# Routed attention groups: gates applied per token, keys projected by rows and transposed, per-group sums added on VectorE

**Profile.** The page is one execution under the profiler, slowest core; times in us unless marked ns, Lnnn a source line. Parts: engine busy times, 40 slices in busy tenths (PEclk is TensorE's granted clock), DMA queues, the critical chain, the costliest instruction groups (busy, mean ns, idle before and its releaser), DMA issues. The chain is left out here.

```text
span 296.6 us, 5251 instructions; the slowest of 8 cores (293.3 to 296.6 us)
## 1 busy us (share of the span) xinstructions
PE 277.6 (94%) x1966; PEld 208.9 (70%) x1966; DVE 185.5 (63%) x435; ACT 160.1 (54%) x384; POOL 128.1 (43%) x96
## 2 busy tenths in 40 slices
PE   8999899999997999999988997997999999999993
PEld 6645544444455788869866875897979998998872
DVE  2248978884416598534794157666788366758662
ACT  3453846777834312344756152547863795683820
POOL 4126448700001007700558265362679389764300
PEclk9999999999999999999979979999999999999998
DMA  6991230000007900000000049042000000000002
GB/s 187 260 291 43 104 123 22 1 3 1 2 0 205 297 33 2 0 0 2 0 1 2 0 141 257 33 141 71 2 0 2 3 1 0 2 0 2 1 0 73
DMA packets 5577, 17.12 MB, mean 58 GB/s; under 512 B 544, under 2 KB 2336, under 8 KB 5168
## 3 DMA queue, kind: packets, MB, share of 16 engines
q1 hardware_dynamic: 5120, 13.64, 15.6%
q0 software_dynamic: 432, 3.15, 2.9%
HBM read 16.23 MB, written 0.52 MB: 56 GB/s over the span
## 5 line engine op out<-in xcount | busy, mean ns | idle before, releaser
L1102 DVE TENSOR_REDUCE mtok<-ps 128x1 f32<-128x512 f32 x64 | 40.1, 683 | 8.4 <-PE ps L652 8.2
L441 ACT ACTIVATE p_t<-ps 128x1024 f32<-128x1024 f32 x32 | 31.2, 1021 | 9.3 <-PE ps L678 9.1
L1633 ACT ACTIVATE p<-ps,fneg 128x129 f32<-128x129 f32 x64 | 22.6, 375 | 7.5 <-DVE fneg L2070 7.5
L652 PE MATMUL ps<-stack_k,stack_q 64*128 64x512 f32 x64 | 23.0, 441 | 1.3 <-DVE mtok L1102 1.0
L1554 POOL TENSOR_TENSOR p<-p,frec 128x1032 f32<-128x1032 f32 x7 | 13.4, 1912 | 24.6 <-DVE frec L2078 24.6
L691 PE MATMUL ps<-p_t,va 128*32 128x256 f32 x256 | 19.0, 388 | 0.0
L1543 POOL TENSOR_TENSOR w_lo<-raw_second,w_hi 128x1024 fp32r<-128x1024 f32 x6 | 14.3, 2406 | 10.7 <-ACT w_hi L1581 10.7
L652 PEld LDWEIGHTS ps<-stack_k,stack_q 64*128 64x128 f32 x64 | 9.7, 184 | 12.4 <-issue 9.2
L2020 DVE SCALAR_TENSOR_TENSOR not_after<-ps,logits,mask_b 128x512 bf16<-128x512 f32 (+3 forms) x32 | 15.5, 541 | 4.7 <-PE ps L1728 4.7
L1751 PE MATMUL ps<-xg_hi,w_hi 128*128 128x256 f32 (+1 forms) x64 | 18.3, 286 | 0.1
L329 POOL TENSOR_TENSOR small<-small 128x4 f32<-128x4 f32 x2 | 2.1, 1040 | 36.7 <-DVE small L1272 36.7
(11 more groups left out here) (323 smaller groups left out, 820.0 us busy)
## 6 DMA issues: line engine op xcount, KB each, us to landing
mlp_raw<-in_wm POOLq DMA_DIRECT2D x3, 1024.0 KB, 6.4
raw_first<-in_ws SPq DMA_DIRECT2D x6, 512.0 KB, 5.7
raw_second<-in_ws SPq DMA_DIRECT2D x6, 512.0 KB, 4.2
wall<-in_wc SPq DMA_DIRECT2D x1, 2312.0 KB, 14.6
wa<-in_wa SPq DMA_DIRECT2D x2, 512.0 KB, 7.4
wb_raw<-in_wb SPq DMA_DIRECT2D x1, 896.0 KB, 12.5
x<-in_x SPq DMA_DIRECT2D x1, 512.0 KB, 3.8
out<-x SPq DMA_DIRECT2D x4, 128.0 KB, 2.8
```

Of the source, the lines that this page charges most:

```text
L441: act.activation(p_t[:, step % 2, 2 * b:2 * b + 2, :], halves(bank(exp_banks(h), 2)), ACT.Exp, scale=0.25)\
L652: pe.matmul(bank(score_bank(u)), stack_q[rows, pair, c * P:(c + 1) * P], stack_k[rows, pair, :], start=True, stop=True).then_inc(s["s_ps"], 1)
L1102: dve.tensor_reduce(mtok[:, c, column:column + 1], bank(score_bank(u)), AX, ALU.max).then_inc(s["smax"], 1)
L1633: act.activation(p[:, u // 2, h, :], bank(2 * (u % 2) + a // 2)[:, (a % 2) * S1:(a % 2 + 1) * S1], ACT.Exp, bias=fneg[:, c:c + 1], accum_o ...
```

**Timings so far.**

| | us |
|---|---|
| median of 3 runs | 299.58 (299.32 to 300.49) |
| the profiled execution | 298.37 |
| its span on the slowest core | 296.6 (cores: 293.3 to 296.6) |
| TensorE busy | 277.6 (94%) |
| VectorE busy | 185.5 (63%) |
| ScalarE busy | 160.1 (54%) |
| GpSimd busy | 128.1 (43%) |

**Task.**

```python
def _L0_ffn_ref(x, w_qr, w_kvr, w_q, w_kv, w_out, null_kv, null_token):
    NQ, NK, H, DH = (256, 128, 8, 64)            # g = 4 groups, n = 512 tokens, d = 256
    q_logits = jnp.einsum('bnd,gd->bgn', x, w_qr)
    q_top, q_idx = jax.lax.top_k(q_logits, NQ)
    q_scores = jax.nn.sigmoid(q_top)[..., None]
    queries = x[bidx, q_idx]
    kv_logits = jnp.einsum('bnd,gd->bgn', x, w_kvr)
    kv_top, kv_idx = jax.lax.top_k(kv_logits, NK)
    kv_scores = jax.nn.sigmoid(kv_top)[:, :, None, :, None]
    key_values = x[bidx, kv_idx]
    q = jnp.einsum('bgnd,ged->bgne', queries, w_q)
    kv = jnp.einsum('bgnd,ged->bgne', key_values, w_kv)
    k, v = jnp.split(kv, 2, axis=-1)
...
    v = v * kv_scores
...
    attn = jax.nn.softmax(jnp.einsum('bghid,bghjd->bghij', q, k) * DH ** (-0.5), axis=-1)
    o = jnp.einsum('bghij,bghjd->bghid', attn, v)
...
    o = jnp.einsum('bgne,gde->bgnd', o, w_out)
    o = o * q_scores
    summed = jnp.zeros_like(x).at[b2, flat_idx].add(flat_o)
    counts = jnp.zeros((b, n), x.dtype).at[b2, flat_idx].add(1.0)[..., None]
    meaned = summed / jnp.clip(counts, 1e-05)
    return jnp.where(counts > 0, meaned, null_token)
```

**Patch.** Five things are changed together in the routed stage.

- Query gates: before, each group gathered the sigmoid gates of its 256 query places by matmul and multiplied the outputs by them on the way out of PSUM. Now the gate stays with the token: `gate` = sigmoid / count, per token and group, is applied when a group's scattered sum is added to `x1`. Only the gates of the 128 keys are still gathered.
- Sums: each group's scatter is a sum of its own, added to `x1` by VectorE (`added`), instead of one accumulation over four groups; the last group's goes to banks 2 and 3.
- Keys: projected by rows (tokens on partitions, 512 features in one row) with the gathered tokens as the stationary side, copied to SBUF by ScalarE (`key_rows`) and transposed by TensorE (`key_columns`) into bank 4.
- Order on TensorE: the place row moves from behind the value projection to before the null rows, and the key transposes stand between the two sets of probability transposes.
- Order on ScalarE: the three weight copies of group `n + 2` all come after the high keys; before, the first came ahead of them.

```diff
--- before.py
+++ after.py
@@ -1416,7 +1416,7 @@
         row_sum = sb("row_sum", [P, R, NT])
         place = sb("place", [P, R, NT])
         sig = sb("sigmoids", [P, NT, R])
-        sg = sb("sg", [P, NT, 2, G, 2], F32R)
+        sg = sb("sg", [P, NT, G, 2], F32R)
 
         w_raw = (t["raw_first"], sb("raw_second", [P, WS_N]))
         w_hi = sb("w_hi", [P, 2, WS_N], F32R)
@@ -1450,6 +1450,8 @@
         frec = sb("frec", [P, 16])
         seen = sb("seen", [P, G, NT])
         cnt = sb("cnt", [P, 4, NT])
+        gate = sb("token_gate", [P, NT, G])
+        k_tok = sb("k_tok", [P, E])
 
         def const(name):
             if name in CR:
@@ -1484,7 +1486,7 @@
             "hot", "xg_ps", "xg_ready", "score_ps", "score_ready", "q_ps", "k_ps", "v_ps", "qT_ready",
             "kT_ready", "v_ready", "s_ps", "fneg_ready", "exp_done", "frec_link", "p_ready",
             "pT_ps", "pT_ready", "pn_columns", "pn_ps", "pn_high", "pn_ready", "o_ps", "oT_ready", "oT_lo", "wo_hi", "wo_lo", "out_ps", "oq_hi", "oq_lo",
-            "hot_t", "sum_ps", "fin")}
+            "hot_t", "sum_ps", "fin", "added", "kt_ps", "kt_ready")}
         for name in ("nvw_steps", "stored", "raw00", "raw01", "raw02", "wall_loaded", "null_low"):
             s[name] = t[name]
 
@@ -1492,6 +1494,9 @@
 
             if value > 0:
                 eng.wait_ge(s[name], value)
+
+        def sum_bank(n, k):
+            return (2 if n == G - 1 else 6) + k // 2
 
         def row_of(m):
 
@@ -1589,6 +1594,10 @@
                         r = slice(64 * hh, 64 * hh + 64)
                         act.activation(part[r, :, hh, NK:S1], null_key[r, n, :].bitcast(F32), ACT.Copy)
 
+            def key_rows(n):
+                act.wait_ge(s["kt_ps"], n + 1)
+                act.activation(k_tok[:, :], bank(4), ACT.Copy).then_inc(s["kt_ready"], 1)
+
             def high_keys(n):
                 act.wait_ge(s["k_ps"], n + 1)
                 for hh in range(2):
@@ -1620,7 +1629,7 @@
                 act.wait_ge(s["score_ready"], n + 1)
                 act.wait_ge(s["v_ps"], n + 1)
                 need(act, "o_ps", (n - 1) * 2)
-                act.activation(v[:, n % 2, :], bank(4), ACT.Copy, scale=score[:, n % 2, 2:3])\
+                act.activation(v[:, n % 2, :], bank(4), ACT.Copy, scale=score[:, n % 2, 0:1])\
                     .then_inc(s["v_ready"], 1)
 
             def exps(n, u):
@@ -1636,10 +1645,9 @@
                                    accum_out=fden[:, c:c + 1]).then_inc(s["exp_done"], 1)
 
             def outputs(n, c):
-                need(act, "sum_ps", n)
+                need(act, "sum_ps", 2 * n)
                 act.wait_ge(s["out_ps"], n * 2 + c + 1)
-                act.activation(oq_hi[:, c, :], bank(5 - c)[:, 0:D], ACT.Copy,
-                               scale=score[:, n % 2, c:c + 1]).then_inc(s["oq_hi"], 1)
+                act.activation(oq_hi[:, c, :], bank(5 - c)[:, 0:D], ACT.Copy).then_inc(s["oq_hi"], 1)
 
             act.activation(sig[:, :, :], logits[:, :, :], ACT.Tanh, scale=0.5).then_inc(s["gates_act"], 1)
             high_weights(0)
@@ -1651,12 +1659,13 @@
             null_keys(0)
             gathered(0, 0)
             act.wait_ge(s["gates_dve"], 1)
-            act.activation(sg[:, :, :, :, 0], sig[:, :, :].rearrange("p t (c g) -> p t c g", c=2), ACT.Copy)\
+            act.activation(sg[:, :, :, 0], sig[:, :, G:R], ACT.Copy)\
                 .then_inc(s["gates_act"], 1)
             gathered(0, 1)
             high_weights(1, [0])
             queries(0, 0)
             queries(0, 1)
+            key_rows(0)
             high_weights(1, [1])
             high_keys(0)
             high_weights(1, [2])
@@ -1683,12 +1692,11 @@
                 if more:
                     queries(n + 1, 1)
                     null_keys(n + 1)
+                    key_rows(n + 1)
                     output_weights(n)
-                    if n + 2 < G:
-                        high_weights(n + 2, [0])
                     high_keys(n + 1)
                     if n + 2 < G:
-                        high_weights(n + 2, [1, 2])
+                        high_weights(n + 2)
                 else:
                     outputs(n - 1, 1)
 
@@ -1788,21 +1796,22 @@
             def key_proj(n):
                 pe.wait_ge(s["qT_ready"], n * 2 + 1)
                 pe.wait_ge(s["w_lo"], 3 * n + 2)
+                parts(bank(4), [x for d in range(ND) for x in three(
+                    (xg_hi[:, d, NQ:W2], xg_lo[:, d, NQ:W2]),
+                    (ws(w_hi, n, "wk")[:, d, :], ws(w_lo, n, "wk")[:, d, :]))]).then_inc(s["kt_ps"], 1)
+
+            def key_columns(n):
+                pe.wait_ge(s["kt_ready"], n + 1)
                 for e in range(NE):
-                    es = slice(e * P, (e + 1) * P)
-                    last = parts(bank(4)[:, e * NK:(e + 1) * NK],
-                                 [x for d in range(ND) for x in three(
-                                     (ws(w_hi, n, "wk")[:, d, es], ws(w_lo, n, "wk")[:, d, es]),
-                                     (xg_hi[:, d, NQ:W2], xg_lo[:, d, NQ:W2]))])
+                    last = pe.transpose(bank(4)[:, e * NK:(e + 1) * NK], k_tok[:, e * P:(e + 1) * P], ident)
                 last.then_inc(s["k_ps"], 1)
 
-            def route_scores(n, c):
+            def route_scores(n):
                 pe.wait_ge(s["qT_ready"], n * 2 + 2)
                 for k in range(NT):
-                    last = pe.matmul(bank(5)[:, 256 + 2 * c:258 + 2 * c], hot[:, k, c * P:(c + 1) * P],
-                                     sg[:, k, c // 2, n, :], start=(k == 0), stop=(k == NT - 1))
-                if c == 2:
-                    last.then_inc(s["score_ps"], 1)
+                    last = pe.matmul(bank(5)[:, 256:258], hot[:, k, NQ:W2],
+                                     sg[:, k, n, :], start=(k == 0), stop=(k == NT - 1))
+                last.then_inc(s["score_ps"], 1)
 
             def value_proj(n):
                 pe.wait_ge(s["kT_ready"], n * 2 + 2)
@@ -1887,17 +1896,21 @@
                 if n == 0:
 
                     pe.wait_ge(s["place"], R)
+                if n == G - 1:
+                    pe.wait_ge(s["pT_ready"], n * 4 + 4)
+                elif 0 in tiles:
+                    need(pe, "added", n * NT)
                 pe.wait_ge(s["hot_t"], n * 2 + 2)
                 for c in tiles:
                     pe.wait_ge(s["oq_lo"], n * 2 + c + 1)
                     for k in range(NT):
                         for part in (oq_hi, oq_lo):
-                            last = pe.matmul(bank(6 + k // 2)[:, (k % 2) * D:(k % 2 + 1) * D],
+                            last = pe.matmul(bank(sum_bank(n, k))[:, (k % 2) * D:(k % 2 + 1) * D],
                                              hot_t[:, c, k * P:(k + 1) * P], part[:, c, :],
-                                             start=(n == 0 and c == 0 and k % 2 == 0 and part is oq_hi),
-                                             stop=(n == G - 1 and c == 1 and k % 2 == 1 and part is oq_lo),
+                                             start=(c == 0 and k % 2 == 0 and part is oq_hi),
+                                             stop=(c == 1 and k % 2 == 1 and part is oq_lo),
                                              skip_group_check=True)
-                        if c == 1 and (k == NT - 1 or (n == G - 1 and k == NT // 2 - 1)):
+                        if c == 1 and k % 2:
 
                             last.then_inc(s["sum_ps"], 1)
 
@@ -1933,8 +1946,8 @@
             pe.wait_ge(s["compared"], NT * EARLY_RANKS)
             keep_warm(3, 1)
             pe.wait_ge(s["gates_dve"], 2)
-            for c in range(3):
-                route_scores(0, c)
+            route_scores(0)
+            key_columns(0)
             logit_row(4)
             value_proj(0)
             for n in range(G):
@@ -1986,13 +1999,13 @@
                 if n == 0:
                     earlier_sums(5)
                     logit_row(6)
+                route_scores(n + 1)
+                place_row(n)
                 null_to_rows(n)
-                for c in range(3):
-                    route_scores(n + 1, c)
-                    if c < 2:
-                        to_keys(n, 1, c)
+                to_keys(n, 1, 0)
+                key_columns(n + 1)
+                to_keys(n, 1, 1)
                 value_proj(n + 1)
-                place_row(n)
                 weigh(n)
                 if n == 0:
                     earlier_sums(6)
@@ -2030,7 +2043,7 @@
 
             def one_hot_back(n):
                 dve.wait_ge(s["place_ps"], n + 1)
-                need(dve, "sum_ps", n)
+                need(dve, "sum_ps", 2 * n)
                 for c in range(2):
                     dve.tensor_scalar(hot_t[:, c, :], bank(0), const("part")[:, c:c + 1], None,
                                       ALU.is_equal).then_inc(s["hot_t"], 1)
@@ -2043,6 +2056,7 @@
                 dve.tensor_scalar(cnt[:, 3, :], cnt[:, 0, :], 0.0, None, ALU.is_equal)
```

(35 more changed lines are left out.)

**Effect.** The edit cost 1.5% of the run time.

The kernel with the change took 303.72 us (303.59 to 304.83, 4 runs), the one before 299.77 us (299.32 to 300.49, 4 runs): slower, ratio 1.0153 with a 95% interval of 1.0127 to 1.018. That is 3.95 us between the medians and 4.6 us by the ratio.

The account below looks back on a forecast made before the run. TensorE, hardly ever waiting, was to lose its saving to new waits on the keys' and ScalarE chains: +0.3 + 2.6 + 1.2 + 0.6 + 0.2 = +4.9 us, slack perhaps returning 0.7; predicted 303.8 us, range 300.0 to 306.5.

Parts of the forecast that it names:

- The saving: TensorE, routed stage: wide key matmuls and two gate sets fewer, less added key transposes, net 1.6 us a group, 6.5 in four.
- The keys' chain: Key projection to value projection: keys' columns about 0.9 us later, TensorE idle about 2 us, +0.6 us in group 2.
- the first keys: The first keys were forecast to add 0.3 us.
- The ScalarE chain: Null columns' copy behind three copies delays compare, back one-hot and next scores: +2.6 us in group 0, +1.2 in group 1.
- The adds fit idle time: VectorE: adds other than the sums added at the tail fit its idle time, so no term in the sum.
- The tail: End of the kernel: the sums added there cost 0.2 us.
- some slack: Allowance against the summed +4.9 us: slack may take back 0.7 us.

**Why the prediction was right.**

**The main cause.** The change made the kernel about 4 us slower because it made two things come later that TensorE waits for, directly or through another engine: the keys' columns, and behind them in ScalarE's queue the null columns' copy. TensorE had hardly waited before; the change saved work there and got idle time in its place: over the four groups it was busy 3.3 us less and idle 7.8 us more. With all its operations kept, but the key transposes moved ahead of the null rows and the probability transposes, and the weight copies moved behind the null columns' copy, the kernel took 299.5 us instead of 303.72, against 299.77 before the change.

In what follows a stretch runs from one group's first scores to the next group's, the last one to TensorE's end; there are four, and they took 92.84 us before and 97.28 after.

**The saving was sized right, and none of it reached the end.** The forecast was 1.6 us of TensorE time a group, from fewer and wider key matmuls and one gate set instead of three. Measured in group 1: key projection 2.71 to 1.47 us, gates from three sets of 0.44 to one of 0.45, transposes +0.44: 4.03 to 2.36, 1.7 us saved. TensorE's busy time in that group's stretch fell by 1.02 us only, in part because the matmuls just ahead of the new waits are counted to their ends. 24 matmuls in 2.71 us are 0.113 us each for 128 columns that stream, and transposes of 128 columns take 0.11 us each; the query projection's matmuls of 256 columns start 0.12 us apart, so the short ones are not paced by the columns that stream. The Trainium skill, page "TensorE: Matmul & The Clock Gate", section "LDWEIGHTS (loading the stationary operand)", gives P / 1.2 ns for the load of P stationary columns; by it a load of 128 columns would take an estimated 107 ns, and the trace's spacing of 0.113 us agrees (the record of one load lasts longer, 0.19 us, but the loads overlap).

**The keys' chain: right, with the wait a little too big.** The forecast had the keys' columns 0.9 us later, because their transposes stand behind gates, place row, null rows and half of the probabilities on TensorE, and about 2 us of idle TensorE ahead of the value projection, for +0.6 us in group 2 and +0.3 us for the first keys. Measured: counted from the start of the key projection, the columns end at 3.73 us instead of 2.71; TensorE waits 1.69 us for the low keys (VectorE's low half, the last step of the chain); group 2 is 0.68 us longer, and the time ahead of group 0 0.21 us. With the keys alone put back to columns, all the rest as changed, the four stretches took 92.88 us instead of 97.28 and the kernel 299.56 and 299.84 us: the late keys are worth 4.4 us in the order in which the change has them. The two effects are not independent, since the null columns' copy waits behind the high keys: moving only the transposes earlier gave 301.87 us, 2.0 us less over the stretches.

**The ScalarE chain: right in size, with group 1 by a partly different path.** The forecast was that three weight copies behind later keys would hold back the null columns' copy, and with it VectorE's compare, the back one-hot and the next scores: +2.6 us in group 0 and +1.2 in group 1. Measured +2.65 and +1.27 (on three of the eight cores about 1 us of the first lies ahead of the stretch instead). In group 0 after the change each step starts as the one before ends. Before the change it did not quite: VectorE read the null columns at 218.55, 0.84 us after their copy had ended, because it was still copying transposed probabilities:

```profile
217.36 1.28 DVE L2102 COPY pT<-ps 128x512 f32<-128x512 f32 x2
...
218.55 0.46 DVE L2108 SCALAR_TENSOR_TENSOR pnT<-pn_hi,co,ps 32x256 fp32r<-32x256 f32 x1
```

In group 1 TensorE's waits were 1.69 us for the low keys and 0.53 us for ScalarE's copy of the values, which also stands behind the null columns' copy; the one-hot, which the forecast named, was ready 0.03 us after TensorE's own work. With only the weight copies moved behind the null columns' copy, groups 0 and 1 got 1.2 and 0.8 us shorter and group 2 stayed as it was (302.04 us in all), so with the weight copies out of the way more than half of the +2.65 us was still there, from the later keys. And with keys by columns, where only the place of one weight copy differed, it still cost 0.97 and 0.57 us.

**The adds fit idle time: right.** In the kernel with the key projection and ScalarE's order as before, and gates, separate sums and 16 adds as changed, the stretches summed to 91.33 us against 92.84 before the change. Four adds take 1.6 us; in group 1 they end 0.3 us before the scores that VectorE's next instruction waits for.

**Two terms that missed.** The tail was put at +0.2 us and measured -0.16 (20.33 to 20.17 us). There four adds do stand ahead of the first low output on VectorE, but the second output ends the kernel, and its two copies took 0.84 us instead of 0.99 from the start of the high half to the end of the low half: without the gate both are faster (last section), which was not in the sum. And the 0.7 us that "some slack" was to take back were not found: the stretches and the time ahead of them add up to +4.65 us, close to the 4.6 us that the ratio of 1.0153 gives. The median of 303.72 us lies on the forecast of 303.8 partly by luck, because those items and the spread of the runs nearly cancel.

**What to carry over.**

On an engine that never waits, work removed is worth only what the next wait leaves of it: before counting a saving, follow the operand that the following instruction needs and ask whether that chain got shorter too. Filler between a producer and its reader (here gates and transposes between key and value projection) has a use; taking it out, or moving the producer behind it, uncovers the chain. A copy with no hurry (weights two groups ahead) belongs behind every small copy in the same in-order queue that a reader waits for.

**What the hardware showed beside this.**

A ScalarE copy got faster by losing its per-partition factor. Groups of ScalarE over the stage, before and then after (mean ns is the number before the last bar):

```profile
L1641 ACT ACTIVATE oq_hi<-ps,score 128x256 fp32r<-128x256 f32 x8 | 3.9, 481 | 6.8 <-PE ps L1883 6.8
```

```profile
L1650 ACT ACTIVATE oq_hi<-ps 128x256 fp32r<-128x256 f32 x8 | 3.1, 390 | 7.3 <-PE ps L1892 7.0
L1632 ACT ACTIVATE v<-ps,score 128x512 f32<-128x512 f32 x4 | 2.7, 675 | 3.8 <-issue 2.2 <-PE ps L1759 1.6
L1599 ACT ACTIVATE k_tok<-ps 128x512 f32<-128x512 f32 x4 | 2.4, 597 | 3.5 <-PE ps L1759 3.5
```

The same 128x256 copy takes 91 ns less without `score`, and of the two 128x512 copies of one kernel the one without it takes 78 ns less. The Trainium skill, page "ScalarE: Activation LUTs", section "What ACT_TABLE_LOAD costs", says that each per-partition pointer operand adds about 93 ns to an activation; the trace's 91 ns agrees, and the 78 ns of the wider pair are a little less. On VectorE the low half went from 481 ns as a three-operand instruction with that factor to 420 ns as a plain subtraction.

TensorE's clock fell on three cores behind a wait that the change had made. The value projection of group 0 in the kernel after, windows on TensorE of core 4 and then of core 2:

```profile
200.51:202.00 1.49, 1.49 (x6) 1.00 0.22 25
```

```profile
195.85:198.33 2.48, 2.48 (x6) 0.56 0.32 68
```

On both cores TensorE had just stood idle 1.69 us for the first low keys. Core 4 kept a granted clock of 1.00, the level of 2.4 GHz, and took 1.49 us for the six matmuls; core 2 was granted 0.56, mostly the level of 1.2 GHz, and took 2.48 us. Cores 3 and 7 were granted 0.58 and 0.52. The kernel before has no such wait there, and on all its eight cores the time up to the first scores was the same within 0.1 us. The slower projection did not make the next group's scores later: on cores 2, 3 and 7 TensorE then had no wait for VectorE's one-hots in the next gather, where core 4 waited 1.28 us. Why some cores kept their clock after the same wait, no run shows.
